# A small strided load of x, into a scratch, between the first two loads of x of an attention block on eight cores

## The edit

A load of sixteen pieces of 128 float32 (512 bytes) is issued between the first and the second load of x: the first 512 bytes of every 32nd row of 2 KB, thus one piece from each 64 KB of x, to 16 partitions of a scratch. No instruction reads the scratch. SyncE waits for the load at its end.

```diff
 X_LOADS = [(0, 1), (1, 1), (2, 2), (4, 2), (6, 2)]
+FIRST_ROWS = 16
...
         xs = sb("xs", [P, TILES, EMBED])
+        first_rows = sb("first_rows", [FIRST_ROWS, P])
...
-        w_loaded, wf_loaded, table_loaded = map(sem, ("w_loaded", "wf_loaded", "table_loaded"))
+        w_loaded, wf_loaded, table_loaded, first_loaded = map(
+            sem, ("w_loaded", "wf_loaded", "table_loaded", "first_loaded"))
...
             for k, (i0, n) in enumerate(X_LOADS):
+                if k == 1:
+                    sp.dma_start(first_rows[:, :], x[::CHUNKS * P // FIRST_ROWS, 0:P]).then_inc(first_loaded, 16)
                 rows = x[i0 // CT * P:(i0 // CT + 1) * P, i0 % CT * EMBED:(i0 % CT + n) * EMBED]
                 sp.dma_start(xs[:, i0:i0 + n, :].rearrange("p t e -> p (t e)"), rows).then_inc(x_loaded[k], 16)
...
             for s in out_order:
                 store(sp, s)
+            sp.wait_ge(first_loaded, 16)
             sp.wait_ge(out_stored, 16 * len(STAGES))
```

## What the kernel has to compute

```python
def _quant_dequant(x_flat):                 # per block of 128 values, fp8 e4m3
    xb = x_flat.reshape(-1, 128)
    s = jnp.max(jnp.abs(xb), axis=1, keepdims=True) / 448.0
    return ((xb / s).astype(jnp.float8_e4m3fn).astype(jnp.float32) * s).reshape(x_flat.shape)

xn = _layernorm(x, axis=-1)                 # x: (2, 1024, 256) float32
q = xn @ Wq                                 # 16 heads of 16; the last 12 dimensions of a head are rotated (RoPE)
c_kv = xn @ Wkv_down                        # 256 -> 64
k, v = c_kv @ Wk_up, c_kv @ Wv_up
weights = softmax(where(causal, -inf, qf @ kf.T / 4))
out = x + weights @ v + _quant_dequant(xn) @ _quant_dequant(weight).T
```

## Baseline

| what | value |
|---|---|
| time, median of 3 | 56.54 us (56.5 to 56.75) |
| the profiled execution's own time, and its span | 56.77 us, 55.0 us |
| spans of the eight cores | 54.1 to 55.0 us |
| busy: PE, DVE, ACT, POOL | 88%, 83%, 72%, 68% of the span |
| chain that ended last: DVE, PE, DMA, POOL | 48%, 16%, 11%, 7% |
| one piece of the chain: DMA xs<-x, core 1 | from 1.64 us, 6.10 us long |
| issue of one load of x on SyncE's queue, core 1 | 376 to 429 ns |
| from issue to landing, loads of x, core 1: 128 KB, 256 KB (medians) | 2.7 us, 6.3 us |

### Profiler output for the unedited kernel

How to read it: one execution, slowest core, us unless ns; L and a number is a source line. 1 busy time by engine, 2 the same in 40 slices (tenths; PEclk the granted TensorE clock), 3 DMA queues, 4 the chain that set the end, 5 groups by cost and what they waited for, 6 DMA issues and landing times.

```text
span 55.0 us, 1730 instructions; the slowest of 8 cores (54.1 to 55.0 us)
## 1 busy us (share of the span) xinstructions
PE 48.2 (88%) x636; PEld 31.9 (58%) x636; DVE 45.7 (83%) x148; ACT 39.7 (72%) x82; POOL 37.2 (68%) x89
## 2 busy tenths in 40 slices
PE   4999979999995978999996989898999998999800
PEld 2334649979963665866564537344456387869300
DVE  3447039999999999999999999999999998499540
ACT  1998664676545959499989547998997998998100
POOL 4789300115999999994999989899603939941820
PEclk9999999999999999999999999999999999999999
DMA  0599781000000000000000000000000000020042
GB/s 0 163 325 39 162 292 56 0 0 0 0 6 6 12 0 0 0 6 0 0 12 0 0 0 0 0 0 12 0 0 0 0 0 12 0 48 0 12 95 48
DMA packets 2264, 1.79 MB, mean 33 GB/s; under 512 B 1232, under 2 KB 1872, under 8 KB 2256
## 3 DMA queue, kind: packets, MB, share of 16 engines
q1 hardware_dynamic: 1152, 1.26, 10.6%
q10 hardware_dynamic: 1104, 0.43, 2.9%
HBM read 1.43 MB, written 0.26 MB: 31 GB/s over the span
## 4 chain that ended last, share of the span: by engine, by line
DVE 48%; PE 16%; DMA 11%; POOL 7%; issue 7%; ACT 5%; SPq 1%; DVEq 0%; ACTq 0%; POOLq 0%
DVE block_max L938 23%; DMA xs<-x 11%; PE ps L1194 5%; DVE amax L481 3%; DVE stats L854 3%; PE ps L1172 3%; POOL summed L651 3%; PE ps L1123 3%; POOL raised L474 2%; ACT probs L799 2%; DVE unit_scale L985 2%; POOL quantized L661 1%; SPq L565 1%; PE ps L1205 1%; DVE newton L867 1%
## 5 line engine op out<-in xcount | busy, mean ns | idle before, releaser
L938 DVE TENSOR_REDUCE block_max<-ps 128x2 f32<-128x512 f32 (+1 forms) x40 | 22.8, 627 | 0.0
L799 ACT ACTIVATE probs<-ps,exp_scale 128x1024 f32<-128x1024 f32 (+1 forms) x20 | 19.7, 1027 | 1.9 <-PE ps L1172 1.7
L1123 PE MATMUL ps<-qk 48*128 48x256 f16 (+1 forms) x80 | 10.8, 260 | 0.3 <-DVE block_max L938 0.2
L1194 PE MATMUL ps<-probs,v_sb 128*17 128x128 f32 (+1 forms) x216 | 9.8, 310 | 0.0
L1172 PE MATMUL ps<-qk 50*128 50x128 f16 (+1 forms) x108 | 8.8, 235 | 0.4 <-DVE qk L548 0.2
L651 POOL TENSOR_TENSOR summed<-scaled,raised 128x256 f32<-128x256 f32 (+1 forms) x9 | 6.1, 700 | 0.9 <-PE ps L1138 0.9
L854 DVE BATCH_NORM_STATS2 stats<-xs 128x6 f32<-128x256 f32 x8 | 3.2, 420 | 4.0 <-DMA xs<-x 3.9
L1194 PEld LDWEIGHTS ps<-probs,v_sb 128*17 128x17 f32 x216 | 5.0, 97 | 2.5 <-issue 1.1
L661 POOL TENSOR_TENSOR quantized<-summed,raised 128x256 bf16<-128x256 f32 (+1 forms) x9 | 6.1, 697 | 0.3
L1123 PEld LDWEIGHTS ps<-qk 48*128 48x128 f16 x80 | 4.7, 94 | 2.7 <-DVE block_max L938 1.2
L1172 PEld LDWEIGHTS ps<-qk 50*128 50x128 f16 x108 | 4.8, 94 | 2.3 <-ACT probs L799 1.2
(11 more groups left out here) (142 smaller groups left out, 106.3 us busy)
## 6 DMA issues: line engine op xcount, KB each, us to landing
xs<-x SPq DMA_DIRECT2D x3, 256.0 KB, 6.3
xs<-x SPq DMA_DIRECT2D x2, 128.0 KB, 2.7
weights<-wqkv ACTq DMA_DIRECT2D x1, 192.0 KB, 2.9
out<-out_sb ACTq DMA_DIRECT2D x3, 64.0 KB, 1.7
table_sb<-table SPq DMA_DIRECT2D x1, 112.0 KB, 6.3
w_sb<-wffn SPq DMA_DIRECT2D x1, 64.0 KB, 6.0
out<-out_sb ACTq DMA_DIRECT2D x1, 32.0 KB, 1.5
out<-out_sb SPq DMA_DIRECT2D x1, 32.0 KB, 1.6
```

What stands on the lines that cost most here:

```text
L799: nc.scalar.activation(probs[:, k % PR, :, 0:w].rearrange("p (g b) n -> p b g n", b=PAIR_HEADS), ps[:, low:high + 1:high - low, 0:PAIR_HEA ...
L938: nc.vector.tensor_reduce(maxima, scores, axis=AX.X, op=ALU.max)\
L1123: ins = nc.tensor.matmul(words(half, PAIR_HEADS * w)[:, g * w:(g + 1) * w], qk[rows, i // CT, 1, g, q0:q0 + P], qk[rows, u, 0, g, 0:w], st ...
L1194: ins = nc.tensor.matmul(ps[32 * h:32 * h + VC, O_BANK, at:at + n * P], v_sb[:, j + m, h, :], probs[:, k % PR, h, m * n * P:(m + 1) * n * ...
```

## Measured

The edit cost 1.4% of the run time.

The kernel became slower: 57.51 us (57.3 to 57.57) against 56.64 us (56.5 to 56.77) of before, ratio 1.0137, 95% interval 1.0108 to 1.0165. The profiled execution of after took 57.56 us. (The 56.54 us above are the median of three executions of the kernel before, the 56.64 us that of four.) Forecast were 55.9 us and a range of 55.2 to 56.8 us, so both the direction and the range were missed.

What follows compares the result with a forecast made beforehand. The prediction took the loads of x to bound the first 8 us, with VectorE waiting for the third on slowest core 1. Its sum was 56.54 - 0.6 = 55.9 us, range 55.2 to 56.8 us.

Steps and rivals of the forecast that it cites:

- What bounds the kernel there: First 8 us: loads of x set the pace; core 1's VectorE idles 2.55 us until the third lands, 7.76 us.
- That the stall comes from first accesses to new parts of x, and can be paid ahead: Wait for the third load: shared first-access latency, which the small load's early touches run down while other loads stream.
- the gain of 1.5 us in the sum: Wait for the third load, core 1: 1.5 us of stall go, so with 0.4 us of issue it lands 1.1 us earlier.
- The price of the issue, 0.42 us: SyncE's queue: one more issue, about 0.42 us, sends the second load of x and all that follow out later.
- That not all of a shift reaches the end: To the kernel's end: of about 1.1 us at core 1's third load, about 0.6 us is won on the slowest core.
- That the second load has room: Second load of x: it can go out later by the issue, since VectorE idles from 5.2 us on.
- The way to the other side, 56.9 us: First loads: stall unrelated to addresses, or small load holds second load; +0.4 us, 56.9 us; slower by over 0.5%: 0.19.

## Looking back

### Why the prediction was wrong

The main cause of the slowdown (57.51 against 56.64 us, ratio 1.0137) is the issue of the small load on SyncE's queue. It takes 0.42 us and puts off the four loads of x behind it, the second from 1.17 to 1.64 us and the third from 1.64 to 2.09 us, in the stretch where VectorE waits for the third. With no small load, and only a wait that lets the second load of x out at 1.60 us and the third at 1.97 us, the kernel took 57.05 us, where the change took 57.32 us and the kernel before 56.43 us on the same chip. With the small load issued by ScalarE, it took 56.72 us against 56.52 us before.

- **What bounds the kernel there: right.** The prediction had VectorE wait for the third load of x on the slowest core. It does, until 7.76 us before and until 8.48 us after. From that load to the first block maximum it is 10.19 us in both, and from there to the end 37.1 us in both.
- **That the stall comes from first accesses to new parts of x, and can be paid ahead: this step failed, and the direction with it.** In the kernel before, core 1 moved only 25 GB/s from 4.5 to 5.0 us at a DMA share of 1.02. That shows packets open and little data; it doesn't say why. The cause was argued, not read. With sixteen pieces from all over x the slowest core still moved only 119, 78 and 31 GB/s in the three microseconds from 3.6 us, and with the pieces from the first chunk alone the time was the same, 57.23 against 57.32 us. With the far pieces asked for by ScalarE at the same moment, and SyncE undisturbed, nothing was won: 56.72 against 56.52 us. So the gain of 1.5 us in the sum was nil, and on the slowest core the third load was used at 8.48 us, where the prediction had it near 6.7 us.
- **The price of the issue, 0.42 us: right in length, too small in effect.** A wait that put the second load off by 0.33 us and the third by 0.24 us cost 56.85 - 56.52 = 0.33 us. One that put the second off by 0.43 us and the third by 0.33 us cost 57.05 - 56.43 = 0.62 us, with an interval of 0.43 to 0.77 us (0.0076 to 0.0136 of 56.43). So by these medians the delay passes to the end at least one for one. Nothing behind takes it up, as the fixed 37.1 us show.
- **That not all of a shift reaches the end: not tested, and for a delay it was the other way.** The prediction read from cores 3 and 5 that an earlier third load brings less than its full time. Six cores of before were indeed bound by later loads of x, but no gain came to test it on. A delay did not find its loads shifted together: with the wait that issued the third load 0.33 us later, VectorE used it 0.9 us later in the mean of the cores (7.5 against 6.6 us), while the last load of x landed at 8.80 against 8.75 us. In each of the three traces in which the third load is issued at 1.64 us, four of eight cores used it before 6.5 us; in the six traces in which it is issued later, none of 48 did. So with the change the third load came to bind all eight cores. Each kernel was traced in one execution, and why a small delay does this is not shown.
- **That the second load has room: not contradicted.** On core 2 of after VectorE could take the second tile's statistics only at 5.36 us, and that core ended at 54.7 us, among the first. The cost came through the third load.
- **The way to the other side, 56.9 us: the right mechanism, undersized.** It had the stall unrelated to the addresses and 0.4 us of delay left. Measured were 57.51 - 56.64 = 0.87 us. Of the missing 0.5 us, some 0.2 us is that the delay of 0.43 us cost 0.62 us. The other 0.27 us lies between the change and the wait alone. It can be the 0.12 us by which the wait let the third load out ahead of the change (1.97 against 2.09 us), which comes to 0.62 / 0.33 * 0.12 = 0.23 us by an estimate, or the small load itself in the queue, or no difference at all, since the ranges and intervals of the two overlap and the mean span of the cores was the same, 54.82 and 54.81 us.

The Trainium skill, "DMA: Bandwidth & Descriptors", section "Issuing engines are not separate DMA queues", says that issuing from several engines saves only the sequencer's time, usually small beside the transfer. The runs agree on what is saved: with the 0.42 us moved from SyncE to ScalarE, 56.72 us was measured, against 57.02 us for the small load on SyncE, with its pieces from the first chunk of x, in the same session. They also show that in this stretch that small time was most of the matter.

What stays open is what makes the stall. On the slowest core of every traced kernel it comes between 3.6 and 6.6 us, with 14 to 90 GB/s in its lowest microsecond, whether the small load is far, near or absent. It does not come on every core: with the small load behind all loads of x, core 2 never fell below 246 GB/s there, used the third load at 5.61 us and ended first, at 53.8 us. No run here varied what else could make it, such as the size or shape of the loads of x or the number of cores that load at once. It also stays open whether the cores really lie further apart with the small load. The slowest was 0.65 and 0.60 us above the mean with it and 0.43 us with the wait, but single executions of these kernels lie between 0.29 and 0.85 us.

### What to carry to other kernels

Where the chain starts with loads from one queue and every engine waits for them, the issue of a load, 0.37 to 0.44 us here for 8 KB as for 256 KB, is on the critical path for all loads behind it: put what is not urgent behind them, where the same load cost nothing (ratio 1.001). A row of low GB/s with open packets shows that there is a stall and not what makes it, so before counting on paying it ahead, time the same request to memory that is in use anyway, and a wait of the same length. Check in the trace that the wait matches at the load that the engines wait for, and not only at the next one: here it was right within 0.04 us at the second load and 0.12 us short at the third. When a delay and a gain are weighed, follow each core to the same mark in the middle of the kernel: if the rest is constant, as the 37.1 us here, a shift ahead of it counts in full.

### What the runs showed of the hardware

A load of 8 KB took 3.3 us from issue to landing in the slowest core of after, no less than a load of 128 KB there (3.0 us, median of two). The Trainium skill, "DMA: Bandwidth & Descriptors", section "Anatomy of one DMA — SWDGE (gpsimd) path", gives a constant part of about 2 us to a DMA whatever its size, for one issued by GpSimd. No run here issued one from GpSimd; the stores of 32 KB in this trace, issued by ScalarE and SyncE, took 1.5 and 1.6 us, and the small load, with another ahead of it in its queue, 3.3 us. One kernel, the changed one with the small load's pieces taken from the first chunk of x, gave ratios of 1.0094 (1.0061 to 1.0127) and 1.0146 (1.0109 to 1.0183) in two sessions on the same chip, so that differences of 0.4% between kernels of different sessions say little here.
